# Attention with a search for row maxima: a new order of the searched pieces, and the search behind the products in each step

## The diff under test

Four things: in the far pieces the order of column pieces goes from 3 to 12 and then 0 to 2, to 3, 2, 1, 0 and then 4 to 12; the places of four near pieces of the first unit move; TensorE issues the products of a step ahead of the step's search; and ScalarE copies the row of maxima ahead of the step's exponential, no longer behind it and the search's copy. No operation is added or taken away.

```diff
--- before.py
+++ after.py
@@ -128,13 +128,13 @@
 
 
 
-NEAR_JS = ((4, 7, 10, 16, 21, 26, 31, 36, 41, 46), (15, 19, 23, 27, 31, 35, 39))
+NEAR_JS = ((5, 9, 13, 17, 21, 26, 31, 36, 41, 46), (15, 19, 23, 27, 31, 35, 39))
 DOUBLE_J = 25
 
 
 def seek_order(u):
 
-    far = [(r, c) for c in [*range(FIRST_PIECE, PIECES), *range(FIRST_PIECE)] for r in range(BLOCKS)
+    far = [(r, c) for c in [*range(FIRST_PIECE, -1, -1), *range(FIRST_PIECE + 1, PIECES)] for r in range(BLOCKS)
            if not near_piece(u, r, c)]
     odd = [(r, c) for r, c in far if (r ^ 1, c) not in far]
     far = [piece for piece in far if piece not in odd]
@@ -1081,9 +1081,9 @@
                 groups = h // REP + 1
                 if s + LAG < STEPS or more:
                     scores(*ahead(h, s), groups if s + LAG < STEPS else (h + 1) // REP + 1)
+                products(h, s, groups)
                 for h2, u, j in searched(h, s, more):
                     seek(h2, u, j, h2 // REP + 1, more or j < ROW_STEP)
-                products(h, s, groups)
 
             first_search(lambda h, u, j: seek(h, u, j, 1))
             for s in range(LAG):
@@ -1110,6 +1110,9 @@
                         if i == pieces[0]:
                             after(act, s_best, joins_before(h, u) + k - SEEN_BUFS + 1)
                     act.activation(to, a_ps[:, bank(u, i), 0:w], ACT.Copy).then_inc(s_copy, 1)
+
+            def take_row(h, u, j):
+
                 if j == ROW_STEP + 1:
                     act.wait_ge(s_row, unit(h, u) + 1)
                     act.activation(q_low[D:P, u, :], a_ps[D:P, ROW_PLACE[1 - u] % A_BUFS, :], ACT.Copy).then_inc(s_max, 1)
@@ -1133,12 +1136,18 @@
             def slot(h, s, more):
                 if s in (TILES - 1, STEPS - 1):
                     take_sums(h, s // TILES)
+                for search in searched(h, s, more):
+                    take_row(*search)
                 if s + LAG < STEPS or more:
                     exponentials(*ahead(h, s))
                 for search in searched(h, s, more):
                     seek(*search)
 
-            first_search(seek)
+            def seek_and_row(h, u, j):
+                take_row(h, u, j)
+                seek(h, u, j)
+
+            first_search(seek_and_row)
             for s in range(LAG):
                 exponentials(0, s)
             through_heads(slot)
```

## The program it belongs to

```python
Q = (q @ Wq).reshape(Bq, Mq, H, D).transpose(0, 2, 1, 3)
K = (kv @ Wk).reshape(Bq, Nk, HKV, D).transpose(0, 2, 1, 3)
V = (kv @ Wv).reshape(Bq, Nk, HKV, D).transpose(0, 2, 1, 3)
Q, K = _apply_rope(Q, cos_q, sin_q), _apply_rope(K, cos_k, sin_k)
K, V = jnp.repeat(K, GROUPS, axis=1), jnp.repeat(V, GROUPS, axis=1)
scores = jnp.einsum('bhqd,bhkd->bhqk', Q, K) * scale
rel = jnp.clip(jnp.abs(jnp.arange(Mq)[:, None] - jnp.arange(Nk)[None, :]), 0, MAX_REL - 1)
scores = scores + rel_pos_bias[:, rel][None]
attn = jax.nn.softmax(jnp.where(m, scores, -1000000000.0), axis=-1)
out = jnp.einsum('bhqk,bhkd->bhqd', attn, V)
x = x + out.transpose(0, 2, 1, 3).reshape(Bq, Mq, H * D) @ Wo
# then x = x + tanh(layernorm(x) @ weight @ aux_weight1 @ aux_weight2 + bias)
```

## Where the time went without the edit

| what | before |
| --- | --- |
| median of 3 runs, us | 1904.47 (1903.59 to 1906.46) |
| profiled execution: time, us | 1904.91 |
| profiled execution: span, us | 1903.1 |
| TensorE matmuls busy | 1799.3 us, 95% |
| VectorE busy | 1746.5 us, 92% |
| ScalarE busy | 1628.1 us, 86% |
| GpSimd busy | 470.1 us, 25% |
| mean granted TensorE clock, of full speed | 0.99 |

### Its profile

One profiled execution on the slowest core, in us unless ns is written; L12 is line 12 of the kernel. 1 busy time (PEld: TensorE's weight loads), 2 busy tenths in 40 slices (PEclk: granted clock), 3 DMA queues, 4 the chain that ended last, 5 costly groups with the idle time before them and its releaser, 6 DMA issues. The chain is left out here.

```text
span 1903.1 us, 48182 instructions
## 1 busy us (share of the span) xinstructions
PE 1799.3 (95%) x18614; PEld 1131.7 (59%) x18614; DVE 1746.5 (92%) x2749; ACT 1628.1 (86%) x3219; POOL 470.1 (25%) x422
## 2 busy tenths in 40 slices
PE   4896999999999999999999999999999999999997
PEld 1351566666656666666656666666656666666667
DVE  6865899999999999999999999999999999999995
ACT  2646899999989899999989999999989999999963
POOL 3751222222121222222221212221222212122220
PEclk9998999999999999999999999999999999999999
DMA  7556000000002100000103000000113000000100
GB/s 253 191 176 198 22 6 27 7 27 7 32 19 79 38 6 28 6 27 7 35 25 96 18 7 23 6 28 6 38 36 93 7 27 7 6 24 6 35 2 12
DMA packets 49078, 80.48 MB, mean 42 GB/s; under 512 B 6448, under 2 KB 28080, under 8 KB 48848
## 3 DMA queue, kind: packets, MB, share of 16 engines
q1 hardware_dynamic: 48848, 77.39, 12.8%
HBM read 58.84 MB, written 18.53 MB: 41 GB/s over the span
## 5 line engine op out<-in xcount | busy, mean ns | idle before, releaser
L1124 ACT ACTIVATE prob<-s_ps 128x512 f32<-128x512 f32 x1632 | 981.1, 616 | 133.7 <-DVE s_ps L1238 103.6
L1249 DVE TENSOR_TENSOR prob_lo<-prob 128x1024 bf16<-128x1024 f32 (+1 forms) x816 | 869.7, 1071 | 40.1 <-ACT prob L1124 36.6
L1074 PE MATMUL o_ps<-values,prob 128*128 128x129 f16 x6528 | 789.3, 221 | 2.5 <-ACT o_sb L1130 0.3
L1112 ACT ACTIVATE seen<-a_ps 128x512 bf16<-128x512 f32 (+1 forms) x1264 | 756.4, 606 | 11.9 <-PE a_ps L1033 10.7
L1076 PE MATMUL o_ps<-values,prob_lo 128*128 128x65 f16 x6528 | 745.8, 193 | 0.0
L1074 PEld LDWEIGHTS o_ps<-values,prob 128*128 128x128 bf16 x6528 | 605.8, 98 | 194.7 <-ACT o_sb L1130 8.8
L1076 PEld LDWEIGHTS o_ps<-values,prob_lo 128*128 128x128 bf16 x6528 | 589.0, 98 | 176.1 <-issue 1.6
L1298 POOL TENSOR_TENSOR prob_lo<-prob 128x512 bf16<-128x512 f32 x272 | 339.8, 1249 | 1301.6 <-DVE prob_lo L1249 1301.6
L1033 PE MATMUL a_ps<-k_seek,q_seek 128*128 128x512 f16 (+1 forms) x1664 | 614.2, 375 | 39.2 <-DVE near_top L1158 9.2
L1055 PE MATMUL s_ps<-q_hihi,k_hilo 128*128 128x512 f16 x1632 | 620.3, 380 | 3.6 <-ACT prob L1124 3.6
L1056 PE MATMUL s_ps<-q_low,k_high 128*128 128x512 f16 x1632 | 619.3, 379 | 0.0
(11 more groups left out here) (124 smaller groups left out, 609.4 us busy)
## 6 DMA issues: line engine op xcount, KB each, us to landing
table<-bias_scr SPq DMA_DIRECT2D x16, 896.0 KB, 4.5
v_scr<-vst SPq DMA_DIRECT2D x13, 516.0 KB, 4.1
values<-v_scr SPq DMA_DIRECT2D x24, 258.0 KB, 2.9
k_scr<-parts SPq DMA_DIRECT2D x12, 512.0 KB, 3.7
k_hilo<-k_scr SPq DMA_DIRECT2D x48, 128.0 KB, 2.9
q_scr<-parts SPq DMA_DIRECT2D x8, 512.0 KB, 3.4
q_hihi<-q_scr SPq DMA_DIRECT2D x64, 64.0 KB, 2.2
ctxT<-in_ctxT SPq DMA_DIRECT2D x13, 256.0 KB, 5.8
```

The costliest lines, as they stand in the source:

```text
L1074: pe.matmul(acc, prob_hi[:, buf(h, s), rows, 1], values[:, t, :], start=(place == 0 and r % 2 == 0), stop=False, skip_group_check=True)
L1112: act.activation(to, a_ps[:, bank(u, i), 0:w], ACT.Copy).then_inc(s_copy, 1)
L1124: act.activation(prob[:, buf(h, s), :], s_ps[:, s % S_BUFS, :], ACT.Exp, scale=1.0 / SCALE).then_inc(s_exp, 1)
L1249: dve.tensor_tensor(prob_lo[:, bufs, :], prob[:, bufs, :], prob_hi[:, bufs, :, 1], ALU.subtract).then_inc(s_lo, 1)
```

## Measured

Faster: a run takes 1.5% less time than it did.

| what | before | after |
| --- | --- | --- |
| median, us | 1905.45 (4 runs, 1903.59 to 1906.46) | 1876.87 (4 runs, 1874.74 to 1877.84) |
| ratio, 95% interval | | 0.985, 0.9832 to 0.9867 |
| profiled execution: span, us | 1903.1 | 1874.2 |
| TensorE matmuls busy, us | 1799.3 | 1789.5 |
| VectorE / ScalarE busy, us | 1746.5 / 1628.1 | 1741.7 / 1624.2 |

A forecast was written before the change was run, and what follows sets the result against it. TensorE was taken to set the pace, VectorE close behind with about 3% to spare. Gains of 7 (key loads), 7 (row of maxima) and 5 (freed buffers) less 4 (VectorE) made 15 us, to 1889 us, range 1876 to 1904.

The forecast's parts named there:

- Key loads: Search's three waits where the next group's keys load, 7.4 us; moving pieces 2 to 0 forward wins nearly all 7 us.
- Short waits: TensorE's small search and row waits; products ahead of the search give room: 7 of 11.8 us and 5 of 9.
- the row of maxima: Matmul waiting for negmax, 6.5 us, and search waiting for q_low, 5.3 us; products first and earlier copy win 7 of 11.8.
- freed buffers: TensorE's waits for freed buffers, 4.6 and 4.4 us; the room behind the products covers most, 5 of 9 us.
- The mis-sized term: The change removes no matmul or copy, so it can only win back TensorE's idle time.
- Loss at VectorE: Near pieces come later in the step that makes them, so some of VectorE's reserve goes: 4 us back.
- the rival at 1915 us: VectorE waits 0.3 us for each of 261 near pieces, 78 us against some 50 us reserve; slower had chance 0.13.
- room behind the products: Products ahead of the search give waits of 0.3 to 0.5 us in the mean the products' length as room.

## Review

### Why the prediction was right in direction and too small

The main cause of the 28.6 us (1905.45 to 1876.87 us) is that TensorE's stream is no longer held up at three key loads and at three of the 102 steps of a head. The steps give 19.2 us, 1.2 us in each of 16 heads: the search no longer waits for a copied piece (0.54 us of step time), for a near piece (0.51) and for the copy of the row of maxima (0.49), while the step that makes the row takes 0.29 us more. The key loads give 7.9 us. The last 1.7 us lie ahead of the heads, where the first scores start at 193.8 us instead of 195.5; they go with the moved near places: from the first search matmul to the first scores it takes 35.3 to 36.0 us in the four kernels with these places and 37.1 to 37.9 us in the four without.

The direction held, and so did the range (1876 to 1904 us), by 0.9 us; the point forecast, 1889 us, was 12 us too high.

- *Key loads, forecast 7 us: right in cause, in the number partly by luck.* The heads with a key load gained 4.4, 4.3 and 2.8 us where the others gained 1.2, which is 7.9 us more. The load itself, with a half clock behind two of the waits, cost more, 9.6 us in the three steps from the wait on; but then some short waits of these heads did not come. In the kernel with new pieces and near places alone these heads cost nothing extra (104.37 us like all others), and 7.6 us were gained in all. With products first alone the three waits stayed, 7.4 us; with the near places put back in the whole change none of them came. So it is the order of the pieces, as said.

- *Short waits, forecast 7 of 11.8 us for the row of maxima and 5 of 9 us for freed buffers: right in the sum of recorded idle time by luck, wrong in both parts.* The recorded waits from 200 to 1850 us fell from 20.8 to 9.8 us, by 11.0 where 12 were forecast. Both waits for the row are gone whole, 11.8 us. The search's waits for freed buffers are gone too, 9.0 us, but a wait of 9.8 us for another buffer is new: the row is now written where the near piece of place 5 stood, and VectorE reads that piece only after it has made the maxima (maxima done at 653.53 us, near piece at 654.19, row's matmul at 654.34). So freed buffers gained nothing, and 0.8 us were lost there.

- *The mis-sized term: recorded idle was taken for lost time.* A wait also exposes the tail of the matmul before it, about 0.165 us (recorded 0.38 us, next start 0.215 us later), which counts as busy. The search and row waits went from 58 to 15 between 200 and 1850 us; 43 times 0.165 us is 7.1 us, near the 9.8 us by which TensorE's busy time fell. Two key loads cost more again: behind waits of 2.50 and 2.41 us the granted clock fell to one half, about 1.5 us of lost time each (steps of 1.93 and 1.59 us instead of 1.0 us behind the first). An estimate of the whole from the traces is 7.4 + 11.0 + 7.1 + 3.0 = 28.5 us; smaller terms of about 2 us on either side are left out of it (the earlier start and one more half clock in the last head before; new waits for exponentials and low parts after), so that it comes this near is partly luck.

- *Loss at VectorE, forecast 4 us: it did not come, nor did the rival at 1915 us.* VectorE's wait for near pieces went from 1.3 to 0.0 us, and its busy time in the stretch from 300 to 500 us rose from 193.79 to 195.47 of 200 us. It had run far enough behind TensorE's search: in the median a near piece began 0.56 us behind the end of its search in the kernel before and 0.18 us behind it in the kernel after.

- *The reason given for the short waits, room behind the products: only partly.* With products first alone the kernel took 1891.8 us, 13 us less (3 us of it in the heads with a key load, where the waits stayed but no half clock followed), and the loss per step fell from 0.54 to 0.20 us at the wait for a copied piece and from 0.48 to 0.19 us at the wait for q_low; at the two steps at the end of the row's chain nothing changed (1.75 us at the step that makes the row, 1.50 us at the next), as VectorE sets the pace there. The second of them needs the moved near pieces: with the near places put back it took 1.51 us again, not 0.99, and the whole change 1882.5 us, 5.6 us more.

- *The parts depend on each other.* New pieces and near places, products first and the early copy gain 7.6, 13.2 and 8.7 us alone; that this adds up to 29.5 us, near the whole, is because what they take from and give to each other nearly cancels. The early copy is worth 8.7 us alone, 14.9 us behind the new pieces and 5.3 us as the last part. In the old order one of its two waits per head hid behind the wait for a near piece one step earlier; the new order with its near places brings that one out, and so it was in the kernel before in the two heads where a key load took away the wait ahead of it (0.49 us); the products in front cover most of each. Similarly, the pieces alone left a plain head at 104.36 us (104.30 before): they removed 0.42 us at the copied piece and uncovered 0.49 us at q_low, while the step that makes the row and the one behind it stayed at 3.25 us together.

Not run: the products first with the early copy in the old order of pieces, and the new order without the moved near places on the kernel before. What the order of pieces is worth on top of the other two parts is therefore not known by itself. Nor was a place tried for the moved near piece that keeps it out of the row's buffer, so whether the new wait of 9.8 us can be saved is open. Why two of the three key loads were followed by the half clock and the third was not stays open.

### What to carry to other kernels

On an engine that streams, count a short wait by the distance between the starts of its instructions, not by the recorded idle time: here 0.31 us of idle were 0.47 us of lost time, and 0.19 us were lost with no idle recorded at all. Before forecasting that a wait goes, look one step on for the wait that stands hidden behind it, and ask whether the engine waited for is itself without gaps: then issuing something else first does not help. Here it helped to move the near piece to another step (1.50 to 0.99 us), and that brought a new wait one step earlier: ask also whose buffer the moved piece holds.

### What was not expected of the hardware

The granted clock of TensorE behind a wait that lasted 2.50 us, kernel before (columns as in the stretches above):

```profile
550.00:551.00 1.00, 0.97 (x10) 0.73 (x11) 0.00 (x0) 0.56 (x1) 0.00 (x0) 0.73 0.00 0
551.00:552.00 1.00, 1.00 (x4) 0.32 (x3) 0.00 (x0) 0.24 (x2) 0.00 (x0) 0.50 0.06 16
552.00:553.00 1.00, 1.00 (x10) 0.79 (x9) 0.57 (x1) 0.88 (x2) 0.00 (x0) 0.50 0.00 0
553.00:554.00 1.00, 1.00 (x6) 0.41 (x5) 1.00 (x2) 0.27 (x1) 0.00 (x0) 0.57 0.00 0
554.00:556.00 2.00, 2.00 (x26) 1.29 (x24) 1.86 (x5) 1.94 (x5) 0.00 (x0) 1.00 0.00 0
```

The half clock (0.50, 1.2 of 2.4 GHz) came half a microsecond after the matmuls had begun again and was over by 554 us; the steps there took 1.93 and 1.59 us. It came behind the second wait, 2.41 us, and in the last head behind a wait of 2.28 us for negmax. The third wait for a key load, 2.54 us, left the clock at 1.00, and so did all three in the kernel with products first alone. The Trainium skill, page "TensorE: Matmul & The Clock Gate", section "What's actually happening", says that the clock is throttled by default and that activity releases it; the trace is consistent with it, in that the clock was back at 1.00 with the matmuls running again, but no run here shows what released it. So a stall of this size can cost more than its length, and whether it does differs between equal stalls.
